# A mixture-of-experts and Mamba layer on one core: experts with stationary tokens, and the Mamba input stage with z kept for a whole chunk

**Trace summary.** The page is one execution under the profiler, slowest core; times in us unless marked ns, Lnnn a source line. Parts: engine busy times, 40 slices in busy tenths (PEclk is TensorE's granted clock), DMA queues, the critical chain, the costliest instruction groups (busy, mean ns, idle before and its releaser), DMA issues. The chain is left out here.

```text
span 3031.0 us, 39810 instructions
## 1 busy us (share of the span) xinstructions
PE 2353.8 (78%) x13163; PEld 1605.7 (53%) x13163; DVE 2157.1 (71%) x2686; ACT 1219.4 (40%) x1946; POOL 1721.4 (57%) x953
## 2 busy tenths in 40 slices
PE   6985999995999999995658777217867776785886
PEld 5763444444888898882226555105524543552553
DVE  5475777763665666654564776359999999999998
ACT  2110444343545555541223555325544444553443
POOL 0005730003777777767730444448887887887886
PEclk9985999997999999997778888559978997997998
DMA  6625446354888888868953232389877886986772
GB/s 249 238 108 131 99 112 180 97 146 161 259 268 267 262 270 268 264 216 277 325 191 124 114 128 88 129 207 243 219 190 208 218 217 169 231 226 169 230 199 73
DMA packets 312386, 588.83 MB, mean 194 GB/s; under 512 B 32129, under 2 KB 131729, under 8 KB 307138
## 3 DMA queue, kind: packets, MB, share of 16 engines
q1 hardware_dynamic: 281730, 516.57, 56.7%
q0 software_dynamic: 24672, 67.27, 7.9%
q10 hardware_dynamic: 5856, 3.41, 0.5%
HBM read 460.79 MB, written 126.22 MB: 194 GB/s over the span
## 5 line engine op out<-in xcount | busy, mean ns | idle before, releaser
L1929 POOL TENSOR_TENSOR scan_inp<-scan_ub,scan_bc 128x2048 f32<-128x2048 f32 x128 | 583.8, 4561 | 203.4 <-DVE scan_kept L2041 155.3
L1907 ACT ACTIVATE scan_decay<-scan_dtb,scan_a 128x512 f32<-128x512 f32 x512 | 351.9, 688 | 250.8 <-DVE scan_state L2041 190.1
L1961 PE MATMUL scan_ug_ps<-scan_xc,scan_tern_ug 128*128 128x256 f32 x2048 | 299.6, 303 | 133.7 <-DVE scan_h L2062 130.9
L1961 PEld LDWEIGHTS scan_ug_ps<-scan_xc,scan_tern_ug 128*128 128x128 f32 x2048 | 275.0, 206 | 200.9 <-issue 199.9
L992 POOL TENSOR_TENSOR moe_gu_lo<-moe_gu_in,moe_gu_hi 128x2048 fp32r<-128x2048 f32 x64 | 296.0, 4625 | 72.6 <-ACT moe_gu_hi L1073 72.0
L753 ACT ACTIVATE att_probs<-att_st_ps 128x1024 f32<-128x1024 f32 (+1 forms) x192 | 154.8, 810 | 302.7 <-PE att_st_ps L677 206.9
L2053 DVE TENSOR_TENSOR scan_out<-scan_state,scan_bc 128x512 f32<-128x512 f32 x384 | 258.0, 672 | 13.3 <-PE scan_y_ps L1990 12.1
L2041 DVE TENSOR_TENSOR_SCAN scan_state<-scan_decay,scan_inp 128x512 f32<-128x512 f32 x192 | 230.0, 1220 | 31.3 <-POOL scan_inp L1929 20.5
L2041 DVE TENSOR_TENSOR_SCAN scan_state<-scan_decay,scan_carry,scan_inp 128x512 f32<-128x512 f32 x192 | 241.7, 1281 | 8.9 <-ACT scan_decay L1907 5.6
L982 POOL COPY moe_index<-moe_tokens_of 128x2 uint32 (+1 forms) x64 | 72.3, 1130 | 305.7 <-DVE moe_tokens_of L1101 304.6
L780 DVE TENSOR_REDUCE att_top<-att_s_ps 128x1 f32<-128x512 f32 (+3 forms) x256 | 148.0, 590 | 121.1 <-PE att_s_ps L658 65.3
(11 more groups left out here) (232 smaller groups left out, 5557.4 us busy)
## 6 DMA issues: line engine op xcount, KB each, us to landing
scan_tern_ug<-tern SPq DMA_DIRECT2D x128, 512.0 KB, 8.0
moe_gu_in<-in_w_gate SPq DMA_DIRECT2D x64, 512.0 KB
moe_gu_in<-in_w_up SPq DMA_DIRECT2D x64, 512.0 KB
moe_d_in<-in_w_down SPq DMA_DIRECT2D x64, 512.0 KB, 3.4
y_rows<-moe_y SPq DMA_DIRECT2D x64, 512.0 KB, 4.7
scan_dtb<-m_dt SPq DMA_DIRECT2D x128, 256.0 KB, 6.1
scan_ub<-m_u SPq DMA_DIRECT2D x128, 256.0 KB, 9.3
scan_tern_down<-tern SPq DMA_DIRECT2D x128, 256.0 KB, 6.5
```

What stands on the lines that cost most here:

```text
L1907: nc.scalar.activation(decay[:, Q % 2], dtb[:, d % 2, j], ACT.Exp, scale=a_sb[:, CG * d + j, g:g + 1]).then_inc(decay_done, 1)
L1929: nc.gpsimd.tensor_tensor(inp[:, k % 2], ub[:, d % 2], bc[:, (n * SG + g) % BCS, 0, :].unsqueeze(1).broadcast_to([P, CG, CH]), ALU.mult).t ...
L1961: mm = nc.tensor.matmul(ug_ps[:, which], tern_ug[:, F % 4, which, P * k:P * (k + 1)], xc[:, part, k, SUB * sub:SUB * (sub + 1)], start=(k ...
```

**Timings so far.**

| what | us |
|---|---|
| median of three runs | 3037.42 (3032.46 to 3057.61) |
| the profiled execution, its own time | 3032.84 |
| its span | 3031.0 |
| experts: first to last gate_up matmul | 732.8 to 1357.9 |
| experts, 760 to 1360: TensorE busy, of 600 | 579.10 (VectorE 364.44, ScalarE 302.59, GpSimd 458.27; granted clock 1.00; DMA share 0.81) |
| experts: TensorE's waits for gathered rows | 20.6 in 31 waits, longest 1.8 |
| input stage: first input matmul to the start of the last gate copy, four chunks | 1602.9 to 1902.0 |
| input stage, 1750 to 1800, of 50: busy | TensorE 31.67, VectorE 41.62, ScalarE 31.38, GpSimd 24.92 |
| input stage: TensorE's waits at dt_proj for z, chunks 0 to 2 | 33.8 in 3 |
| input stage: VectorE idle between 1749.7 and 1798.5 | 0.74, 2.82, 1.64, 2.02 |

**Computes.**

```python
# experts: E = 64, D = 512, F = 256, C = 256 rows kept per expert, K = 8 of 64 per token
h = jax.nn.silu(jnp.einsum('ecd,edf->ecf', xg, w_gate)) * jnp.einsum('ecd,edf->ecf', xg, w_up)
y = jnp.einsum('ecf,efd->ecd', h, w_down).reshape(E * C, d)
...
# Mamba, ahead of the scan: D_INNER = 1024, D_STATE = 16, DT_RANK = 32
proj = jnp.einsum('bld,ed->ble', hidden_states, in_proj_w)
x, gate = jnp.split(proj, 2, axis=-1)
xc = jax.nn.silu(conv(x) + conv_b)        # causal, depthwise, 4 taps
ssm = jnp.einsum('bld,ed->ble', xt, x_proj_w)
ts, Bm, Cm = jnp.split(ssm, [DT_RANK, DT_RANK + D_STATE], axis=-1)
dt = jnp.einsum('blr,dr->bld', ts, dt_proj_w)
dt = jax.nn.softplus(dt + dt_proj_b)
```

**Modification.** In the experts stage the gathered tokens become the stationary operand: gate and up of one expert are 24 matmuls of 512 columns in place of 48 of 256. h then has tokens on partitions, so TensorE transposes it (four transposes into the PSUM that gate and up have left), and its high and low parts are made from there. Silu starts when all of gate and up is there. In the input stage z has room for all eight blocks of a chunk and dt is written over it; x_proj runs three blocks behind; dt_proj's pairs move to m = 3, 4, 5, 6; the softplus of the last chunk is a routine of its own, in four pairs, with VectorE doing what ScalarE (Abs) and GpSimd (subtract, add) do in the others.

```diff
@@ -893,12 +893,13 @@
         d_hi, d_lo = sb("d_hi", [P, 2, KF, D], F32R), sb("d_lo", [P, 2, KF, D], F32R)
         xg = sb("xg", [P, 2, HALVES, D], F32)
         xt_hi, xt_lo = sb("xt_hi", [P, 2, KD, CAP], F32R), sb("xt_lo", [P, 2, KD, CAP], F32R)
-        act_g = sb("act_g", [P, 2, KF, CAP], F32)
-        h = sb("h", [P, 2, KF, CAP], F32)
+        act_g = sb("act_g", [P, 2, HALVES, F], F32)
+        h = sb("h", [P, 2, HALVES, F], F32)
         h_hi, h_lo = sb("h_hi", [P, 2, KF, CAP], F32R), sb("h_lo", [P, 2, KF, CAP], F32R)
         y = sb("y", [P, 2, HALVES, D], F32)
         xt_ps = ps("xt_ps", [P, KD, CAP], F32)
-        gu_ps = ps("gu_ps", [P, 2, 2, KF, CAP], F32)
+        gu_ps = ps("gu_ps", [P, 2, HALVES, 2, F], F32)
+        ht_ps = [gu_ps[:, b, 0].rearrange("p k t -> p (k t)") for b in range(2)]
         y_ps = ps("y_ps", [P, HALVES, D], F32)
 
         consts_loaded, tbl_f_done, tbl_turned, tokens_done, index_done, gathers_begun = (
...
@@ -1021,16 +1022,22 @@
                 pe.wait_ge(xt_lo_done, e + 1)
                 pe.wait_ge(gu_hi_done, e + 1)
                 pe.wait_ge(gu_lo_done, e + 1)
-                wait(pe, h_done, e - 1)
-                for w, ready in enumerate((gate_ready, up_ready)):
-                    for f in range(KF):
-                        for q, (wa, xa) in enumerate(PRODUCTS):
-                            for k in range(KD):
-                                mm = nc.tensor.matmul(gu_ps[:, b, w, f, :],
-                                                      (gu_hi, gu_lo)[wa][:, b, w, k, P * f:P * (f + 1)],
-                                                      (xt_hi, xt_lo)[xa][:, b, k, :],
-                                                      start=(q == 0 and k == 0), stop=(q == 2 and k == KD - 1))
-                    mm.then_inc(ready, 1)
+                wait(pe, h_lo_done, e - 1)
+                for n in range(HALVES):
+                    for q, (wa, xa) in enumerate(PRODUCTS):
+                        for k in range(KD):
+                            mm = nc.tensor.matmul(gu_ps[:, b, n], (xt_hi, xt_lo)[xa][:, b, k, P * n:P * (n + 1)],
+                                                  (gu_hi, gu_lo)[wa][:, b, :, k, :],
+                                                  start=(q == 0 and k == 0), stop=(q == 2 and k == KD - 1))
+                mm.then_inc(gu_ready, 1)
+
+            def turn_h(e, b):
+                pe.wait_ge(h_done, e + 1)
+                for f in range(KF):
+                    for n in range(HALVES):
+                        mm = nc.tensor.transpose(ht_ps[b][:, CAP * f + P * n:CAP * f + P * (n + 1)],
+                                                 h[:, b, n, P * f:P * (f + 1)], ident[:, :])
+                mm.then_inc(h_turned, 1)
 
             def down(e, b):
                 pe.wait_ge(h_lo_done, e + 1)
...
@@ -1053,23 +1060,26 @@
             def visit(e, b, i):
                 if exists(e, 1):
                     turn(e + 1, 1 - b, i + b)
+                if exists(e, -1):
+                    turn_h(e - 1, 1 - b)
                 gate_up(e, b)
                 if exists(e, -1):
                     down(e - 1, 1 - b)
             pe.wait_ge(tokens_done, 1)
             each_expert(pe, visit)
+            turn_h(E - 1, 1)
             down(E - 1, 1)
 
         @block.scalar
         def _(act):
             def split_x(e, b):
                 act.wait_ge(xt_ready, e + 1)
-                wait(act, up_ready, e - 1)
+                wait(act, gu_ready, e - 1)
                 nc.scalar.activation(xt_hi[:, b], xt_ps[:, :, :], ACT.Copy).then_inc(xt_hi_done, 1)
 
             def split_gu(e, b, i):
                 act.wait_ge(gu_loaded[b], 32 * (i + 1))
-                wait(act, up_ready, e - 1)
+                wait(act, gu_ready, e - 1)
                 nc.scalar.activation(gu_hi[:, b], gu_in[:, b], ACT.Copy).then_inc(gu_hi_done, 1)
 
             def split_d(e, b, i):
...
@@ -1077,21 +1087,27 @@
                 wait(act, y_ready, e - 1)
                 nc.scalar.activation(d_hi[:, b], d_in[:, b], ACT.Copy).then_inc(d_hi_done, 1)
 
+            def split_h(e, b):
+                act.wait_ge(h_turned, e + 1)
+                wait(act, y_ready, e - 1)
+                nc.scalar.activation(h_hi[:, b].rearrange("p k t -> p (k t)"), ht_ps[b], ACT.Copy).then_inc(h_hi_done, 1)
+
             split_gu(0, 0, 0)
             split_x(0, 0)
 
             def visit(e, b, i):
                 if exists(e, 1):
                     split_x(e + 1, 1 - b)
+                if exists(e, -1):
+                    split_h(e - 1, 1 - b)
+                if exists(e, 1):
                     split_gu(e + 1, 1 - b, i + b)
-                act.wait_ge(gate_ready, e + 1)
+                act.wait_ge(gu_ready, e + 1)
                 wait(act, h_done, e - 1)
-                nc.scalar.activation(act_g[:, b], gu_ps[:, b, 0], ACT.Silu).then_inc(act_done, 1)
+                nc.scalar.activation(act_g[:, b], gu_ps[:, b, :, 0], ACT.Silu).then_inc(act_done, 1)
                 split_d(e, b, i)
-                act.wait_ge(h_done, e + 1)
-                wait(act, y_ready, e - 1)
-                nc.scalar.activation(h_hi[:, b], h[:, b], ACT.Copy).then_inc(h_hi_done, 1)
             each_expert(act, visit)
+            split_h(E - 1, 1)
 
         @block.vector
         def _(dve):
...
@@ -1111,21 +1127,26 @@
                 wait(dve, y_stored[b], 16 * i)
                 nc.vector.tensor_copy(y[:, b], y_ps[:, :, :]).then_inc(y_done, 1)
 
+            def low_h(e, b):
+                dve.wait_ge(h_hi_done, e + 1)
+                nc.vector.tensor_tensor(h_lo[:, b].rearrange("p k t -> p (k t)"), ht_ps[b],
+                                        f32(h_hi[:, b]).rearrange("p k t -> p (k t)"), ALU.subtract).then_inc(h_lo_done, 1)
+
             def visit(e, b, i):
                 if exists(e, 1):
                     split_x(e + 1, 1 - b)
+                if exists(e, -1):
+                    low_h(e - 1, 1 - b)
                 dve.wait_ge(act_done, e + 1)
-                dve.wait_ge(up_ready, e + 1)
-                wait(dve, h_hi_done, e - 1)
-                wait(dve, h_lo_done, e - 1)
-                nc.vector.tensor_tensor(h[:, b], act_g[:, b], gu_ps[:, b, 1], ALU.mult).then_inc(h_done, 1)
+                dve.wait_ge(gu_ready, e + 1)
+                wait(dve, h_turned, e - 1)
+                nc.vector.tensor_tensor(h[:, b], act_g[:, b], gu_ps[:, b, :, 1], ALU.mult).then_inc(h_done, 1)
                 dve.wait_ge(d_hi_done, e + 1)
                 nc.vector.tensor_tensor(d_lo[:, b], d_in[:, b], f32(d_hi[:, b]), ALU.subtract).then_inc(d_lo_done, 1)
-                dve.wait_ge(h_hi_done, e + 1)
-                nc.vector.tensor_tensor(h_lo[:, b], h[:, b], f32(h_hi[:, b]), ALU.subtract).then_inc(h_lo_done, 1)
                 if exists(e, -1):
                     copy_y(e - 1, 1 - b, i - 1 + b)
             each_expert(dve, visit)
+            low_h(E - 1, 1)
             copy_y(E - 1, 1, E // 2 - 1)
 
 def combine_phase(nc, consts, x, attnT, Wo, bo, y_rows, row_of, top_w, x1, xnT, next_w, next_parts):
...
@@ -1320,8 +1341,9 @@
         sem = ctx.enter_context(semaphores(nc, "min"))
         HALF = KI // 2
         HALF_ULP = 2.0 ** -24
-        z, ex, lw, fix = (sb(n, [P, HALF, CH], F32) for n in ("z", "ex", "lw", "fix"))
-        u = fix
+        z = sb("z", [P, KI, CH], F32)
+        ex, lw, fix = (sb(n, [P, HALF, CH], F32) for n in ("ex", "lw", "fix"))
+        u, dt = fix, z
         xw_in = ex[:, 0].rearrange("p (k s) -> p k s", s=SSM)
         xw = [sb("xw_hi", [P, KI, SSM], F32R), sb("xw_lo", [P, KI, SSM], F32R)]
         dw_in = z[0:RANK, 0:2].rearrange("p a t -> p (a t)")
...
@@ -1359,8 +1380,12 @@
              "conv_step", "conv_done", "xt_done", "xt_hi_done", "xt_lo_done", "xproj_done", "ts_hi_done", "ts_lo_done",
              "bc_done", "dt_ready", "z_done", "abs_done", "ex_done", "lw_done", "rounded", "lost", "masked", "log_done",
              "dt_done", "u_done", "tail_kept"))
+        last_abs, last_ex, last_lw, last_rounded, last_lost, last_masked, last_log = (sem(n) for n in (
+            "last_abs", "last_ex", "last_lw", "last_rounded", "last_lost", "last_masked", "last_log"))
         MT = 2 * KI
-        XPROJ_AT = KI + 2
+        XPROJ_AT = KI + 3
+        NPAIRS = KI // 2
+        BEFORE_LAST = (NC - 1) * NPAIRS
         block = ctx.enter_context(nc.Block())
 
         def wait(eng, sem_, value):
...
@@ -1373,6 +1398,14 @@
 
         def pair(p):
             return slice(2 * p, 2 * p + 2)
+
+        def last_pairs(first, second):
+            return [first[:, pair(0)], first[:, pair(1)], second[:, pair(0)], second[:, pair(1)]]
+
+        spare = (NC - 1) % 2 ^ 1
+        ex_last = last_pairs(ex, raw[:, :, 0:CH])
+        lw_last = last_pairs(lw, xt[:, spare, 0:HALF])
+        fix_last = last_pairs(fix, xt[:, spare, HALF:KI])
 
         @block.sync
         def _(sp):
...
@@ -1463,10 +1505,10 @@
                         in_proj(n, m)
```

(157 more changed lines are left out.)

3 lines of the change are left out of this document (removed).

**Effect.** The edit saved 1.1% of the run time.

| | before | after |
|---|---|---|
| median, us | 3037.60 (3032.46 to 3057.61, 4 runs) | 3007.68 (3006.04 to 3009.92, 4 runs) |
| profiled execution, us | 3032.84 | 3006.57 |
| its span, us | 3031.0 | 3004.6 |

The ratio is 0.9891, with a 95% interval of 0.9853 to 0.9929. The kernel became faster by about 30 us; the prediction was 3003. One execution among all those in this document, of the kernel before with x_proj three blocks behind, took 3534.55 us at a mean granted clock of 0.62, and no ratio counts it.

What follows compares the result with a forecast made beforehand. TensorE was taken to set the experts' pace, with no engine full in the input stage. Experts +8, input chunks -30 and the stage's end -12 summed to -34 us, giving 3003 us, range 2986 to 3024.

Steps and rivals of the forecast that it cites:

- the gain of z kept whole: Input stage: no stall of z's second half for the first half's dt; 10 us a chunk, 30 in all.
- The idle times' term: Input stage: VectorE's idle 0.74, 2.82, 1.64 and 2.02 us before block 0's xt_lo vanish, 7.2 us in each of three chunks.
- The block's term: Input stage: one more input block of 2.8 us runs ahead of the first x_proj, within the 10 us a chunk.
- the end of the stage: Input stage's last softplus: four pairs replace two successive halves, last product near 1949 instead of 1961.3 us, saving 12 us.
- the experts: Experts stage: matmuls save 0.34 us, transposes add 0.42 an expert, +5 us for 64; with 3 us more, +8 us.
- The 3 us for the gathers: Experts stage: GpSimd's split and gathers start about 0.6 us later; 3 us added for that and a longer tail.
- The other side: Gathers limit experts, +50 us; VectorE gives back a third of input gain; about 3058 us, held unlikely (slower by over 1%: 0.05).

**Why the total came close and one step of it did not.**

- **Main cause of the measured 30 us.** The input stage gave 22.3 us: 13.7 in its four chunks (302.8 to 289.1) and 8.6 behind them (66.3 to 57.7). In the chunks most comes from letting x_proj run three blocks behind the input product, so that TensorE does one more block of 2.7 us before it stands still for the low part of xt. With that put back alone the chunks took 298.9 us; with that alone added to the kernel before they took 293.9 us. Both say 9 to 10 us; z kept whole, with its new order, gives the other 4 to 5.
- **Wrong: the gain of z kept whole.** The prediction had 10 us a chunk, 30 in all: 7.2 from VectorE's idle times (0.74, 2.82, 1.64 and 2.02 us) that were to vanish, and 2.8 from the block. The idle times' term failed: VectorE's path from ts_lo to the first xt_lo took 49.4 us before and 49.1 after in the chunk it was read from, and over three chunks it fell by 3.1 us in all where 21.6 were forecast. TensorE's 11.5 us wait at dt_proj went away, but its wait at x_proj grew from 8.3 to 19.5 us there, since both ended with VectorE.
- **The block's term came out in sum, not as it was worked out.** It was 2.8 us in each of three chunks, 8.4 in all, and the block gave 8.9 to 9.8. Only 4.8 to 5.4 of that lie in those three chunks, 1.6 to 1.8 each on average, because TensorE now waits another 0.90 us for the last low part at the end of each. The other 4.0 to 4.4 us lie in the first chunk, for which the forecast had nothing. There the extra block takes away most of a 3.2 us wait at the first x_proj. It also takes away a slow stretch behind that wait: the next block took 4.84 us at a mean granted clock of 0.53 before, and 2.75 us at 1.00 after.
- **What stands in that step's place.** The change also moved the first dt_proj one block later and put Exp behind one more copy and two more bias steps on ScalarE. I read the removal of waits and never asked what the new order adds. VectorE now sits idle for 4.3 to 4.6 us in each chunk until Exp is there, where it had no wait before. With the old order of dt_proj and of ScalarE's steps put back and z still whole, the path fell to 44.8 us and the chunks to 277.1 us. The kernel took 3001.2 us, which the intervals don't tell from the changed kernel's time. So z kept whole is worth about 12 us more than it shows, 16.8 us in the chunks where 21.6 were forecast (293.9 to 277.1 with x_proj three blocks behind in both); the new order hid it.
- **A second part of that step.** Not all idle time was free to take. In the kernel before the second half's rounding began at 1790.67 and its masks ended at 1798.58, 7.9 us with an idle time of 2.02 in it; after it is 1783.23 to 1791.08, 7.85 us with none. The masks simply took 6.65 us for two in place of 4.59, beside GpSimd's subtraction. With GpSimd's work cut to two columns they took 2.35 us, and the path was 7.9 us shorter: 4.3 by the masks, 4.2 by three copies of three columns that took 0.17 us each and not 1.5 to 1.6, less 0.38 of a new wait. The Trainium skill, SBUF — State Buffer, "Who interferes with whom", says that a VectorE instruction with two SBUF inputs contends with a GpSimd instruction that reads SBUF, and that one with at most one such input, outside VectorE's 2-port modes, does not. By that rule the masks and xt_lo should stretch and the convolution, whose second input is in PSUM, should not. The traces agree: masks 6.65 against 2.35 us for two, three xt_lo 6.21 us against 0.64 for one, but a convolution step 0.75 to 0.78 us with and without GpSimd's work. The small copies have one SBUF input and stretched, so by the rule they would have to run in a 2-port mode; no run here shows the mode.
- **Near, the end of the stage.** Four pairs, overlapped, were to save 12 us in place of two halves in a row. To the end of the last product it is 10.7 us (55.6 to 44.9), to the next stage's first reduction 8.6. In the two executions with the old routine for the last chunk the latter stretch took 66.3 and 66.5 us, in the five with the new one 56.9 to 58.5. The last product was forecast 43.3 us behind the last ts_hi and came at 44.9: VectorE was done early (35.8 against 39.3 us), but the first of GpSimd's four products took 8.93 us beside VectorE, and the other three 2.33 each. Another 2 us lie between that product and the next stage's first work (12.7 in place of 10.7), and no run here separates them.
- **Near in sum, the experts.** The forecast was +8 us: 0.34 saved in matmuls and 0.42 spent on transposes for an expert, and 3 us for later gathers. The traces show 0.27 saved (5.84 to 5.57) and 0.36 spent, 9.67 us an expert where it was 9.54, and 5 to 6 us for the stage. The new stage took 638.4 to 640.5 us in four executions, the old one 632.5 to 636.1 in three. The 3 us for the gathers failed: TensorE waited for them 20.6 us in 31 waits before and 16.4 in 28 after, and 19.5 and 23.4 against 19.3 and 20.0 in other executions of the old and the new stage.
- **Why the total still fits.** The touched parts give -16.4 us where -34 was forecast. Stretches of unchanged code were 10 us shorter in the profiled execution after: 3.1 ahead of the experts, 2.0 in the combine stage, 4.9 in the scan. Over all seven profiled executions the start of the experts lies between 729.7 and 736.2 us, the combine stage between 235.1 and 237.6, and the scan between 1054.1 and 1059.3, so this is drift of that size; I cannot show that the change causes any of it. The kernel before also took 3033.53 us (19 runs) and 3030.09 us (12 runs) in two later series, so 30 us may be some us too many. The total of 3007.68 us within the range of 2986 to 3024 is thus partly luck: half of the forecast gain of the touched parts came.
- **The other side, in part.** The rival was that gathers would become the experts' limit at 0.8 us an expert, while GpSimd's larger overlap takes back a third of the input stage's gain: about 3058 us (its terms add up to between 3055 and 3061). The waits for gathers did not grow. The second half did happen, beside the wait for Exp: in the third chunk the masks took 2.1 us more and the small copies 0.9, together 3.0 of the 10 us forecast for a chunk.

**What to carry to other kernels.**

A wait that is taken from one engine pays only if the engine that ends the *next* wait gets done sooner. Follow that engine's own path through the stage, here VectorE from one fixed instruction to another, before and after, and look whether its length moves; the sum of TensorE's waits, 58.7 and 55.7 us, told the same. When a change removes a wait and reorders the work in one go, price the order by itself: here the later dt_proj and Exp took back 12 us in the four chunks. And running more independent work ahead of a wait that can't be shortened is worth at most that work, here 1.6 to 1.8 us a chunk for a block of 2.7, with or without the rest; it is worth more where it makes the wait so short that the clock stays up, as in the first chunk.

**What the runs showed of the hardware beyond that.**

- GpSimd and VectorE slow each other both ways in float32 work. A GpSimd product of 128x1024 took 2.33 us with VectorE idle. One that began during a chain of VectorE instructions, back to back and with two SBUF inputs each, took 8.93 us and ended 2.2 us behind the chain's end (1930.84 and 1928.65), while the instructions of the chain kept their 1.22 us. On the other side a VectorE copy of only three columns took 1.59 us in place of 0.17. A tiny copy is a poor thing to place beside GpSimd's long ones.
- Twice the columns for half the matmuls saved only 0.27 of 5.84 us an expert. Both stationary sides load 128x128 weights under the running matmul: 0.122 us a matmul of 256 columns and 0.232 of 512, so the cost that goes with a matmul and not with its columns is about 0.012 us (2 x 0.122 - 0.232), an estimate that takes the rest to grow with the columns.
- A wait of 3.2 us (and of 3.4 us in another execution) was followed by some 6 us at a mean granted clock of 0.53 and 0.54, in which TensorE was busy all the time; where the wait was 0.7 us or absent the clock stayed at 1.00.
- Stages with the same code drifted by 2 to 6 us between the seven profiled executions, so a change of 5 us in a stage of 640 was seen only by comparing all seven traces, not by the totals.
